# Transposing quantized rows by DMA within SBUF instead of on TensorE, in a two-layer ternary feed-forward kernel

## What was changed

The transposes on TensorE and ScalarE's copies go away. VectorE takes 1536 off q1 and q2 in place, five instructions of 128x1024 f16 in a tile. SyncE's queue then issues five DMA transposes in a tile, SBUF to SBUF, 256 KB each: one of q1 into q1T, and four of q2 into the quarters of q2T. In the queue they stand between the loads and the stores of rows. TensorE runs its eight groups without anything between them, and each `mm2` group waits for its own quarter.

```diff
+                        def q1_transpose(j):
+                            J = J0 + j
+                            q.wait_ge(s_q1, J + 1)
+                            if J >= 2:
+                                q.wait_ge(s_mm1, 4 * (J - 1))
+                            q.dma_start_transpose(
+                                q1T[J % 2][:].rearrange("p (k t) -> p k t", k=8), q1[:]
+                            ).then_inc(s_q1T[J % 2], 16)
+
+                        def q2_transpose(j, g):
+                            J = J0 + j
+                            sl = slice(g * 1024, (g + 1) * 1024)
+                            q.wait_ge(s_q2o, 4 * J + g + 1)
+                            if J >= 1:
+                                q.wait_ge(s_mm2, 4 * (J - 1) + g + 1)
+                            q.dma_start_transpose(
+                                q2T[:, sl].rearrange("p (k t) -> p k t", k=8), q2[J % 2][:, sl]
+                            ).then_inc(s_q2T[g], 16)
+
                         load(0)
                         load(1)
+                        q1_transpose(0)
                         for j in range(NT + 1):
                             if j + 2 < NT:
                                 load(j + 2)
+                            if j >= 1:
+                                for g in range(4):
+                                    q2_transpose(j - 1, g)
+                            if j + 1 < NT:
+                                q1_transpose(j + 1)
                             if j >= 1:
                                 store(j - 1)
...
+                        def center1(j):
+                            J = J0 + j
+                            v.wait_ge(s_q1o, J + 1)
+                            v.tensor_single_scalar(q1[:], q1[:], 1536.0,
+                                                   op=ALU.subtract).then_inc(s_q1, 1)
...
                             for p in range(4):
                                 sl = slice(p * 1024, (p + 1) * 1024)
                                 v.tensor_scalar(q2[J % 2][:, sl], hg[:, sl], col(j, S2), 1536.0,
                                                 op0=ALU.mult, op1=ALU.add).then_inc(s_q2, 1)
+                            for p in range(4):
+                                sl = slice(p * 1024, (p + 1) * 1024)
+                                v.wait_ge(s_q2, 4 * J + p + 1)
+                                v.tensor_single_scalar(q2[J % 2][:, sl], q2[J % 2][:, sl], 1536.0,
+                                                       op=ALU.subtract).then_inc(s_q2o, 1)
...
-                        q1_transpose(0)
                         for j in range(NT + 1):
-                            cur, pre, nxt = j < NT, j >= 1, j + 1 < NT
-                            if cur:
-                                mm1(j, 0)
-                                mm1(j, 1)
-                                mm1(j, 2)
-                            if pre:
-                                q2_transpose(j - 1, 0)
-                                q2_transpose(j - 1, 1)
-                            if cur:
-                                mm1(j, 3)
-                            if pre:
-                                mm2(j - 1, 0)
-                                q2_transpose(j - 1, 2)
-                                mm2(j - 1, 1)
-                                q2_transpose(j - 1, 3)
-                                mm2(j - 1, 2)
-                            if nxt:
-                                q1_transpose(j + 1)
-                            if pre:
-                                mm2(j - 1, 3)
+                            if j < NT:
+                                for p in range(4):
+                                    mm1(j, p)
+                            if j >= 1:
+                                for g in range(4):
+                                    mm2(j - 1, g)
```

More of the change, by code:

```diff
@@ L43, in build_program @@
     id_f_in = nc.dram_tensor("ident_f32", [128, 128], F32, kind="ExternalInput").ap()
-    id_h_in = nc.dram_tensor("ident_f16", [128, 128], F16, kind="ExternalInput").ap()
     id_b_in = nc.dram_tensor("ident_bf16", [128, 128], BF16, kind="ExternalInput").ap()
@@ L66, in build_program @@
         ident_b = sb("ident_b", [128, 128], BF16)
-        ident_h = sb("ident_h", [128, 128], F16)
         nhalf = sb("nhalf", [128, 1])
@@ L183, in _ @@
                         q.dma_start(ident_b[:], id_b_in).then_inc(s_const, 16)
-                        q.dma_start(ident_h[:], id_h_in).then_inc(s_const, 16)
                         for i, vin in enumerate((lam_in, ba_in, bx_in)):
@@ L195, in _ @@
                     def _(s):
-                        s.wait_ge(s_const, 96)
+                        s.wait_ge(s_const, 80)
                         s.mul(nident[:], ident_b[:], -1.0).then_inc(s_nid, 1)
@@ L326, in _ @@
                         t.wait_ge(s_nid, 1)
-                        t.wait_ge(s_const, 96)
+                        t.wait_ge(s_const, 80)
                         mean(0)
@@ L362, in build_program @@
         s_q1 = sem("s_q1")
-        s_tev = sem("s_tev")
+        s_q1o = sem("s_q1o")
+        s_q2o = sem("s_q2o")
+        s_q1T = [sem(f"s_q1T{i}") for i in range(2)]
+        s_q2T = [sem(f"s_q2T{g}") for g in range(4)]
         s_xb2 = sem("s_xb2")
@@ L366, in build_program @@
         s_c2 = sem("s_c2")
-        s_t1 = sem("s_t1")
-        s_t2 = sem("s_t2")
         s_mm1 = sem("s_mm1")
@@ L392, in ffn_phase @@
                 po = ph.enter_context(nc.psum_tensor(f"{name}_po", [128, 1024], F32))
-                pt = [ph.enter_context(nc.psum_tensor(f"{name}_pt{i}", [128, 1024], F16))
-                      for i in range(2)]
                 def col(j, i, n=1):
@@ L400, in ffn_phase, with wait_q1T, wait_q2T @@
                     0, 1, 2, 3, 4, 5, 6, 8, 12, 13, 14, 16, 17, 18)
[L402 to L406, removed]
+                def wait_q1T(eng, J):
+                    eng.wait_ge(s_q1T[J % 2], 16 * (J // 2 + 1))
+                def wait_q2T(eng, J, g):
+                    eng.wait_ge(s_q2T[g], 16 * (J + 1))
                 def wait_store(eng, J):
@@ L460, in stats @@
                             if J >= 1:
-                                v.wait_ge(s_q1, J)
+                                v.wait_ge(s_q1o, J)
                             v.tensor_single_scalar(xc[:], x[:], col(j, MEAN),
@@ L509, in quant2 @@
                             if J >= 2:
-                                v.wait_ge(s_t2, 4 * (J - 1))
+                                for g in range(4):
+                                    wait_q2T(v, J - 2, g)
                             for p in range(4):
@@ L526, in _ @@
                         quant1(0)
+                        center1(0)
                         for j in range(NT + 1):
@@ L539, in _ @@
                                 evict1(j, 2)
+                            if nxt:
+                                center1(j + 1)
+                            if cur:
                                 gmax(j, 1)
@@ L554, in quant1 @@
                             if J >= 1:
-                                s.wait_ge(s_t1, J)
+                                wait_q1T(s, J - 1)
                             s.activation(q1[:], xc[:], AF.Copy, scale=col(j, S1),
-                                         bias=1536.0).then_inc(s_q1, 1)
+                                         bias=1536.0).then_inc(s_q1o, 1)
                         def gelu(j, p):
@@ L572, in square @@
                                          accum_out=col(j, SQ + hf)).then_inc(s_sq, 1)
[L574 to L588, removed]
                         quant1(0)
-                        q1t_evict(0)
-                        for j in range(NT + 1):
-                            cur, pre, nxt = j < NT, j >= 1, j + 1 < NT
+                        for j in range(NT):
+                            cur, nxt = True, j + 1 < NT
                             if cur:
@@ L601, in _ @@
                                 gelu(j, 2)
-                            if pre:
-                                q2t_evict(j - 1, 0)
-                                q2t_evict(j - 1, 1)
-                            if cur:
                                 gelu(j, 3)
-                            if pre:
-                                q2t_evict(j - 1, 2)
-                                q2t_evict(j - 1, 3)
-                            if nxt:
-                                q1t_evict(j + 1)
-                            if cur:
                                 square(j, 1)
@@ L673, in _ @@
                     def _(t):
[L674 to L695, removed]
                         def mm1(j, p):
@@ L700, in mm1 @@
                             if p == 0:
-                                t.wait_ge(s_tev, tp1(j) + 1)
+                                wait_q1T(t, J)
                             if 4 * J + p >= 2:
@@ L713, in mm2 @@
                             J = J0 + j
-                            t.wait_ge(s_tev, tp2(j, g) + 1)
```

(2 more changed lines are left out.)

## The computation

```python
def act_quant(x):
    scale = 127.0 / jnp.clip(jnp.max(jnp.abs(x), axis=-1, keepdims=True), 1e-05)
    q = jnp.clip(jnp.round(x * scale), -128.0, 127.0) / scale
    return x + jax.lax.stop_gradient(q - x)

def weight_quant(w):                        # ternary: -1, 0, 1 times a scale
    scale = 1.0 / jnp.clip(jnp.mean(jnp.abs(w)), 1e-05)
    q = jnp.clip(jnp.round(w * scale), -1.0, 1.0) / scale
    return w + jax.lax.stop_gradient(q - w)

def bitlinear(x, w, b):
    return jnp.einsum('bsd,fd->bsf', act_quant(rmsnorm(x)), weight_quant(w)) + b

def ffn(x):                                 # D = 1024, F = 4096
    h = jax.nn.gelu(bitlinear(x, w1, b1), approximate=False)
    return bitlinear(h, w2, b2)

x = x + 0.5 * ffn(layernorm(x))             # stage f1
x = x + recurrence(layernorm(x))            # stage g2
x = x + 0.5 * ffn(layernorm(x))             # stage f3
```

## Baseline

| | before |
|---|---|
| time, median of 3 runs | 5134.56 us (5126.26 to 5313.34) |
| profiled execution | 5128.16 us, span of its slowest core 5126.4 us |
| TensorE matmul busy | 4613.8 us (90%) |
| VectorE busy | 3042.5 us (59%) |
| ScalarE busy | 2474.4 us (48%) |
| GpSimd busy | 697.9 us (14%) |
| DMA | 262.07 MB, 51 GB/s over the span |

### One profiled run, no edit

The page is one execution under the profiler, slowest core; times in us unless marked ns, Lnnn a source line. Parts: engine busy times, 40 slices in busy tenths (PEclk is TensorE's granted clock), DMA queues, the critical chain, the costliest instruction groups (busy, mean ns, idle before and its releaser), DMA issues.

```text
span 5126.4 us, 78192 instructions; the slowest of 8 cores (5109.4 to 5126.4 us)
## 1 busy us (share of the span) xinstructions
PE 4613.8 (90%) x27783; PEld 2518.4 (49%) x27783; DVE 3042.5 (59%) x4014; ACT 2474.4 (48%) x2854; POOL 697.9 (14%) x1414
## 2 busy tenths in 40 slices
PE   3489999999999999988888886999999999999999
PEld 3434444444444444446666663444444444444444
DVE  5655555555555555537777775555555555555554
ACT  3444444444444444437777773444444444444443
POOL 0021111111111111100000001111111111111111
PEclk8789999999999999989999997999999999999999
DMA  7511111011111111111222211001100000011000
GB/s 242 161 46 34 35 40 34 34 34 34 34 34 37 39 34 34 34 50 67 87 90 88 83 67 62 34 34 37 39 34 34 34 34 34 34 39 36 34 34 25
DMA packets 69531, 262.07 MB, mean 51 GB/s; under 512 B 7048, under 2 KB 7200, under 8 KB 68896
## 3 DMA queue, kind: packets, MB, share of 16 engines
q1 hardware_dynamic: 69152, 257.07, 14.6%
HBM read 156.38 MB, written 100.66 MB: 50 GB/s over the span
## 4 chain that ended last, share of the span: by engine, by line
PE 58%; issue 14%; DVE 11%; ACT 10%; DVEq 1%; DMA 1%; ACTq 0%; SPq 0%; POOL 0%; POOLq 0%
PE f_po L720 35%; PE f_pm L707 9%; PE g_pg L982 9%; ACT f_sqj L571 3%; DVE f_col L468 3%; ACT f_h L563 2%; PE f_pt L693 2%; ACT f_q2T L587 2%; DVE f_bnb L451 2%; DVE f_bnb L452 1%; DVE g_xnT L853 1%; PE f_pt L681 1%; DVE g_xg L885 1%; ACT g_xnB L908 1%; PE g_to L997 1%
## 5 line engine op out<-in xcount | busy, mean ns | idle before, releaser
L720 PE MATMUL f_po<-w2T,f_q2T 128*128 128x512 fp8e4 x8192 | 1850.6, 379 | 130.6 <-ACT f_q2T L587 130.6
L707 PE MATMUL f_pm<-w1T,f_q1T 128*128 128x512 fp8e4 x8192 | 1818.8, 380 | 9.2 <-ACT f_q1T L579 9.2
L720 PEld LDWEIGHTS f_po<-w2T,f_q2T 128*128 128x128 f16 x8192 | 776.6, 98 | 1036.1 <-issue 188.5
L707 PEld LDWEIGHTS f_pm<-w1T,f_q1T 128*128 128x128 f16 x8192 | 798.4, 98 | 952.7 <-issue 22.4
L563 ACT ACTIVATE f_h<-f_h 128x1024 f32<-128x1024 f32 x512 | 538.2, 1051 | 1058.9 <-DVE f_h L486 1058.9
L486 DVE SCALAR_TENSOR_TENSOR f_h<-f_pm,f_col,f_b1c 128x1024 f32<-128x1024 f32 x512 | 655.5, 1280 | 436.7 <-PE f_pm L707 436.7
L587 ACT ACTIVATE f_q2T<-f_pt 128x1024 f16<-128x1024 f16 x512 | 506.9, 1014 | 711.5 <-PE f_pt L693 711.5
L522 DVE SCALAR_TENSOR_TENSOR f_xb<-f_po,f_col,f_xb 128x1024 f32<-128x1024 f32 x128 | 164.3, 1284 | 1150.5 <-PE f_po L720 1086.6
L493 DVE TENSOR_REDUCE f_col<-f_h 128x1 f32<-128x1024 f32 x512 | 621.8, 1214 | 28.7 <-ACT f_h L563 27.3
L571 ACT ACTIVATE f_sqj<-f_h 128x2048 bf16<-128x2048 f32 x256 | 485.8, 1898 | 0.3
L627 POOL TENSOR_TENSOR f_xb<-f_xb,f_b2c 128x1024 f32<-128x1024 f32 x128 | 301.8, 2358 | 750.3 <-DVE f_xc L462 750.3
(11 more groups left out here) (89 smaller groups left out, 3142.1 us busy)
## 6 DMA issues: line engine op xcount, KB each, us to landing
p_ring<-L_ffn_w SPq DMA_DIRECT2D x80, 512.0 KB, 6.6
f_xb<-L_attn_x SPq DMA_DIRECT2D x64, 512.0 KB, 4.2
xs<-f_xb SPq DMA_DIRECT2D x64, 512.0 KB, 2.8
g_xg<-xs SPq DMA_DIRECT2D x32, 1024.0 KB, 4.9
xs<-g_xg SPq DMA_DIRECT2D x32, 1024.0 KB, 4.0
f_xb<-xs SPq DMA_DIRECT2D x64, 512.0 KB, 3.9
y<-f_xb SPq DMA_DIRECT2D x64, 512.0 KB, 2.9
p_ring<-L_attn_Wa SPq DMA_DIRECT2D x8, 512.0 KB, 4.5
```

Of the source, the lines that this page charges most:

```text
L707: a = t.matmul(pm[i][:, hf * 512:(hf + 1) * 512], q1T[J % 2][:, k * 128:(k + 1) * 128], w1T[:, o:o + 512], start=(k == 0), stop=(k == 7))
L720: a = t.matmul(po[:, n * 512:(n + 1) * 512], q2T[:, fc * 128:(fc + 1) * 128], w2T[:, fc * D + n * 512:fc * D + (n + 1) * 512], start=(fc = ...
```

## A guess before measuring

The prediction took TensorE to bound the feed-forward stages: 1114 us outside the steps plus 128 x 27.6 = 3533 us make 4647 us, and some 50 us for exposed transposes and late quarters give 4700 us, range 4640 to 5700 us.

## Measured

New time over old: 0.9183, so faster.

| | before | after |
|---|---|---|
| time, median of 4 runs | 5130.73 us | 4710.79 us |
| ratio of times, 95% interval | | 0.9183 (0.9162 to 0.9204) |
| profiled execution, span of the slowest core | 5126.4 us | 4707.7 us |
| TensorE matmul busy | 4613.8 us (90%) | 4309.8 us (92%) |
| VectorE busy | 3042.5 us (59%) | 3244.4 us (69%) |

The kernel is 8.2% faster.

A forecast was written before the change was run, and what follows sets the result against it.

The forecast's parts named there:

- a step becomes eight groups of 16 matmuls: TensorE, feed-forward stages: eight groups of 3.45 us make a tile step of 27.6 us, without transposes or copy wait.
- one step of 31.36 us: Feed-forward tile step before, 1506.91 to 1538.27; 3.76 us of it are 40 transposes and the wait for ScalarE's copy.
- The forecast gain of 481 us: TensorE, feed-forward stages: 3.76 us of transposes and copy wait leave each of 128 steps.
- The allowance for the ends: Ends of both feed-forward stages: exposed transposes and late quarters add some 50 us to 4647 us.
- The price of a transpose: SyncE's queue: 256 KB takes 1.4 to 2.1 us at the copies' rate; TensorE's step holds up to 3.9 us.
- The strongest way to a slower kernel: SyncE's queue: 5.5 us per 256 KB transpose, step 35.8 us, time 5700 us; slower by over 2% had chance 0.34.
- The bound was 3.7 us a tile: VectorE, feed-forward stages: five more instructions at up to 0.75 us add 3.7 us; it stays under 27.6 us.
- the prediction's argument: SyncE's queue: update, store, load and five transposes in a row, 8.3 us plus 5R, give 15 to 19 us, hidden.

## Looking back

### Why the prediction was right

The main cause of the 420 us: TensorE set the step of both feed-forward stages (the time from one tile's start of layer one to the next tile's), and the change took 3.44 us out of each step, 31.06 to 27.63 us. 2.25 us of it were the 40 transposes themselves, and the other 1.19 us the wait of layer two for ScalarE's first copy. With the transposes alone put back on TensorE, on data that nobody reads, the changed kernel took 4994.55 us, so they account for 284 us. With ScalarE's copies alone put back, and nobody waiting for them, it took 4710.49 us, so ScalarE's load as such accounts for nothing. The other 136 us are what neither load brings back; the 1.19 us of waiting make up 145 us over 122 steady steps, and in the trace of before ScalarE's copy is the releaser of 130.6 us of TensorE's idle time (126 waits; the idle times come out some 0.17 us short each, since the length printed for the block ahead includes a tail). The row of the page of before, and three lines of one step of before:

```profile
L720 PE MATMUL f_po<-w2T,f_q2T 128*128 128x512 fp8e4 x8192 | 1850.6, 379 | 130.6 <-ACT f_q2T L587 130.6
```

```profile
1517.48 1.06 PE L693 MATMUL f_pt<-ident_h,f_q 128*128 128x128 f16 x16
1522.08 1.91 ACT L587 ACTIVATE f_q2T<-f_pt 128x1024 f16<-128x1024 f16 x2
1523.34 3.61 PE L720 MATMUL f_po<-w2T,f_q2T 128*128 128x512 fp8e4 x16 [1.35 <-ACT f_q2T L587]
```

TensorE had transposed the blocks by 1518.5, but ScalarE took them up at 1522.08: in its program a rounding, a square and a gelu stand ahead of that copy. So the wait came from the place of the copy in ScalarE's order. That part was read from the trace and not isolated by a run; whether another order on ScalarE would have won it back without the change wasn't tried.

**Which engine bounds, and the step after.** The prediction said that TensorE bounds and that a step becomes eight groups of 16 matmuls, 3.45 us each, 27.6 us. The step after is 27.63 us, with no gap.

**The step before was read too long.** The prediction took one step of 31.36 us and saved 3.76 us in each of 128. The steps differ a little, and that one was longer than most: its wait for ScalarE's copy is the 1.35 us above, where the mean of 126 is 1.04 us. Starts of layer one picked from TensorE's timeline of stage f1, before (the third tile, two in a row from the middle, the last tile) and after (the third and the last tile):

```profile
327.39 10.52 PE L707 MATMUL f_pm<-w1T,f_q1T 128*128 128x512 fp8e4 x48
1041.47 10.52 PE L707 MATMUL f_pm<-w1T,f_q1T 128*128 128x512 fp8e4 x48
1072.48 10.52 PE L707 MATMUL f_pm<-w1T,f_q1T 128*128 128x512 fp8e4 x48
2222.28 10.52 PE L707 MATMUL f_pm<-w1T,f_q1T 128*128 128x512 fp8e4 x48
```

```profile
321.71 13.98 PE L694 MATMUL f_pm<-w1T,f_q1T 128*128 128x512 fp8e4 x64
2006.93 13.98 PE L694 MATMUL f_pm<-w1T,f_q1T 128*128 128x512 fp8e4 x64
```

The step in the middle takes 31.01 us; from tile 2 (327.39) to tile 63 (2222.28) the mean of 61 is 31.06 us, and after the change, from 321.71 to 2006.93, 27.63 us. So a step saves 3.44 us, and 2 x 61 steps save 419 us, which is the whole difference of the two spans (5126.4 - 4707.7 = 418.7 us). The forecast gain of 481 us was 62 us too large for two reasons: 0.32 us a step, and six steps at the starts and ends that are no steady steps.

**The allowance for the ends.** The prediction took off 50 us for exposed transposes. In net terms the starts and ends cost next to nothing against before: in the first two tiles 4.3 us are gained in stage f1 and 3.2 us in stage f3, and 4.5 us are lost at the end of each. From the start of the last layer one to the end of the last layer two it was 46.3 us before and is 50.8 us now, because the last tile's transposes have nothing to hide behind (a wait of 6.22 us) and the clock is lower behind it (64 matmuls in 16.82 us in place of 13.98). The gain was put 62 us too high and the allowance of 50 us was not needed; the two errors nearly cancelled. The mechanism was right, but that 4700 us came within 11 us of the result was luck.

**The price of a transpose.** It had no row, and the prediction bounded it by the rate of the 512 KB copies: 1.4 to 2.1 us for 256 KB. Four take the queue 6.76 us, 1.69 us each, and one lands 3.1 us (q1) or 4.1 us (a quarter of q2) after its issue, by the medians of 1000 to 2000 us. The strongest way to a slower kernel, 5.5 us for each, didn't come about. The Trainium skill, "VectorE: DVE Perf Modes", section "The three transpose paths", gives 1309 ns for 128x128; eight of these are in one transpose here, and with one issued every 1.69 us that is 0.21 us for a block, so the figure is not a rate that can be multiplied. The Trainium skill, "Advanced Engine Details and Errata", section "X-Bar Transpose (TRN2)", calls such DMAs as fast as regular ones; the traces don't agree: a transpose of 256 KB lands 3.1 us after its issue and a copy of 512 KB 3.2 us, and per byte the transposes keep the DMA engines busy twice as long as the copies (172 against 342 GB/s at a full share, worked out in the last section).

**VectorE's work.** The bound was 3.7 us a tile, from the f32 form at 0.75 us. The f16 form took 0.42 us, 2.1 us a tile, and VectorE is 70% busy in these stages (698 of 1000 us). Without the five transposes and the five subtractions, and so with layer one and two on constant data, the kernel took 4689.91 us with the same step: in the steps both cost nothing, and some 21 us in all go at the starts and ends.

**Why it is hidden, where the prediction's argument was incomplete.** It laid the output update, the store, the load and all transposes of a step in a row, and called them hidden as long as that row is shorter than 27.6 us. With each of the four quarters transposed three times the row is 30.3 us by that rule, 2.7 us over the step; layer two then waited 5.86 us in one step, 715.0 us over the 128 tiles, and the kernel took 5673.65 us. The row's terms weren't the queue's either: it counted the store and the load until they land, at most 2.8 and 4.2 us, but they hold the queue for 0.33 and 0.38 us. Above all, the rule leaves out that the whole of layer two, 13.8 us, comes after the first quarter lands. What holds is a deadline: the first quarter is issued 2.74 us after layer two of the tile before ends, lands 4.1 us later, and layer one of the next tile gives it 13.8 us. So there are 7.0 us to spare, room for four more transposes ahead of it and not for eight. With each quarter transposed twice, 6.8 us more, the kernel took 4734.69 us; with three times, 13.5 us more, the gain was gone and the kernel took some 540 us more than before the change.

### What to carry to other kernels

When an engine is full in a stage, time it by the starts of its blocks over many steps: the mean of a stage is the term of the sum, and a single step on the timeline can be 1% off. Work that moves to an idle queue is free as long as its first result comes before the moment at which the full engine needs it, so look for that moment and count back from it, instead of adding up everything in the queue. Ask also what stands ahead in that queue: here the transposes are issued behind a store, although the first quarter's data was ready 7 us earlier (the subtraction of q2 ends at 1505.3, the first quarter is issued at 1512.4), and its place in q2T was free before that (the first of the four groups that read q2T starts at 1495.84 and takes 3.45 us). Issuing it ahead of the store wasn't tried.

### What the runs showed of the hardware that was not expected

The transposes move in small packets: the profile's page after the change counts 682744 packets under 512 B where before had 7048, about 1055 for each of the 640 transposes, which is 248 B each. They also keep the 16 DMA engines busy for longer than copies of as many bytes do. SyncE's queue from 1000 to 2000 us (packets, MB, share of the 16 engines), in the changed kernel and in the one without transposes and subtractions:

```profile
q1 hardware_dynamic: 200775, 84.55, 38.4%
q1 hardware_dynamic: 10224, 37.23, 10.9%
```

The copies alone move 37.23 MB at a share of 10.9%, 342 GB/s at a full share; the transposes add 47.32 MB for 27.5%, which is 172 GB/s. While the four quarters run beside a store and a load, from 1512 to 1520 us, the printed share is 1.06 at 253 GB/s, so the DMA engines have nothing to spare there; over 1000 to 2000 us it is 0.39, and TensorE's steps didn't show it.

GpSimd's small operations became slower with the same instructions. From 1000 to 2000 us, by line, the scale of layer two after the change:

```profile
L668 POOL TENSOR_SCALAR f_col<-f_col 128x1 f32<-128x1 f32 x36 | 68.7, 1909 | 8.5 <-POOL f_col L664 8.5
L664 POOL TENSOR_TENSOR f_col<-f_col,nhalf 128x1 f32<-128x1 f32 x36 | 43.6, 1212 | 5.4 <-POOL f_col L661 0.2
```

Before they took 294 and 552 ns. They now run at the same time as VectorE's roundings and subtractions of q2 (the first from 1503.59 to 1505.48, VectorE's subtractions from 1503.89 to 1505.32); before, they ran some 8 us behind VectorE's roundings, since ScalarE's last square of a tile came later. Two other kernels point to the overlap in time. With ScalarE's copies alone put back, which delays that square, the two operations come behind the subtractions and take 296 and 554 ns, and the operation that now stands beside the subtractions takes 1469 ns, where it took 193 ns before the change. Without the subtractions the first takes 315 ns, and the second, still beside the roundings, 1164 ns. VectorE isn't slowed: its subtraction of 128x1024 takes 419 ns beside GpSimd's operations and 416 ns where GpSimd is idle. By what the two engines get in each other's way was not isolated; nothing on the path waits for these operations.

Behind a wait TensorE ran for a while at the lower of its two clock levels, 1.2 in place of 2.4 GHz. In one step of the kernel with each quarter transposed three times the granted clock is 0.50 from 1547.9 to 1553 us, behind the wait of 5.86 us, and 1.00 from 1554 us. After the 6.22 us at the end of stage f3 the mean granted clock is 0.83 from 4686 to 4704 us, and the kernel with each quarter transposed three times had a mean of 0.92 from 1000 to 2000 us. Such a wait costs more than its length: in that step 5.86 us of idle time and 2.68 us in the matmuls behind it (16.66 against 13.98 us).
